# Second attention: its fills dealt out over eight steps in another order

## The diff under test

The fills of each step are listed anew: one `q` or one `o` in each of the eight steps, where the fourth had two and the third none. `pv`, `yt`, `nt` and `r` move beside them, and of the fills that lagged two batches (LATE 2) only the last `r` is left. The steps in which GpSimd adds the bias and issues the gathers (BIAS1_AT) and roots (ROOT1_AT), and in which VectorE sums (ADD_AT) and norms (NORM1_AT), move too, and ScalarE copies the next batch's keys after step 3 in place of step 5.

```diff
-FILLS1 = ((("q", 2), ("r", 1), ("nt", 3)),
-          (("q", 3), ("yt", 0), ("r", 2)),
-          (("pv", 2), ("yt", 1), ("pv", 3), ("yt", 2), ("r", 3)),
-          (("yt", 3), ("o", 0), ("q", 0)),
-          (("o", 1),),
-          (("o", 2), ("nt", 0)),
-          (("o", 3), ("nt", 1)),
-          (("q", 1), ("pv", 0), ("pv", 1), ("r", 0), ("nt", 2)))
+FILLS1 = ((("q", 2), ("r", 3)),
+          (("q", 3), ("pv", 2)),
+          (("pv", 3), ("yt", 0), ("o", 0)),
+          (("o", 1), ("yt", 1)),
+          (("o", 2), ("yt", 2), ("nt", 0)),
+          (("o", 3), ("yt", 3), ("r", 0), ("nt", 1)),
+          (("q", 0), ("pv", 0), ("r", 1), ("nt", 2)),
+          (("q", 1), ("pv", 1), ("r", 2), ("nt", 3)))
 FILL1_ORDER = [f for step in FILLS1 for f in step]
-LATE = {("nt", 3): 2, ("r", 1): 2, ("r", 2): 2, ("r", 3): 2, ("q", 2): 0, ("q", 3): 0, ("pv", 0): 0, ("pv", 1): 0, ("q", 0): -1,
-        ("q", 1): -1, ("yt", 0): -1, ("yt", 1): -1, ("yt", 2): -1, ("yt", 3): -1}
+LATE = {("r", 3): 2, ("q", 2): 0, ("q", 3): 0, ("pv", 0): 0, ("pv", 1): 0, ("q", 0): -1, ("q", 1): -1,
+        ("yt", 0): -1, ("yt", 1): -1, ("yt", 2): -1, ("yt", 3): -1}
 BEFORE_EXP = 2
 NORM3_AT = {4: 0, 5: 1, 6: 2, 7: 3}
-
-BIAS1_AT = {0: (2, 0), 1: (2, 1), 5: (2, 2), 6: (2, 3)}
-ADD_AT = {1: (2, 0), 2: (2, 1), 7: (2, 2), 0: (1, 3)}
-ROOT1_AT = {2: (2, 0), 3: (2, 1), 0: (1, 2), 1: (1, 3)}
-NORM1_AT = {3: (2, 0), 4: (2, 1), 1: (1, 2), 2: (1, 3)}
+KEYS_AT = 3
+
+BIAS1_AT = {4: (2, 0), 5: (2, 1), 7: (2, 2), 0: (1, 3)}
+ADD_AT = {6: (2, 0), 7: (2, 1), 0: (1, 2), 1: (1, 3)}
+ROOT1_AT = {0: (1, 0), 1: (1, 1), 2: (1, 2), 3: (1, 3)}
+NORM1_AT = {1: (1, 0), 2: (1, 1), 3: (1, 2), 4: (1, 3)}
...
-                        if s == 5 and 0 <= n + 1 < B:
+                        if s == KEYS_AT and 0 <= n + 1 < B:
                             keys(n + 1)
```

## The program it belongs to

```python
x = x + jnp.tanh(g_xattn[0]) * _L0_xattn_ref(...)
x = x + jnp.tanh(g_ffn[0]) * _L0_ffn_ref(_layernorm(x, axis=-1), ...)
x = x + jnp.tanh(g_xattn[1]) * _L1_xattn_ref(_layernorm(x, axis=-1), ctx_768, ...)   # this part
x = x + jnp.tanh(g_ffn[1]) * _L1_ffn_ref(_layernorm(x, axis=-1), ...)

def _L1_xattn_ref(x, y, wq, bq, wk, bk, wv, bv, wo, bo):
    q = (x @ wq + bq).reshape(B, SQ, N_HEADS, D_HEAD)
    k = (y @ wk + bk).reshape(B, SKV, N_HEADS, D_HEAD)
    v = (y @ wv + bv).reshape(B, SKV, N_HEADS, D_HEAD)
    scores = jnp.einsum('bqhd,bkhd->bhqk', q, k) / jnp.sqrt(jnp.asarray(D_HEAD, x.dtype))
    attn = jax.nn.softmax(scores, axis=-1)
    out = jnp.einsum('bhqk,bkhd->bqhd', attn, v).reshape(B, SQ, D_EMBED)
    return out @ wo + bo
```

## The kernel as it stood

| what | value |
|---|---|
| median of three runs | 3909.21 us |
| the profiled execution's own time | 3915.45 us |
| its span | 3913.7 us |
| TensorE (PE) busy over the span | 3687.4 us (94%) |
| VectorE (DVE) busy | 2914.7 us (74%) |
| ScalarE (ACT) busy | 1886.7 us (48%) |
| GpSimd (POOL) busy | 1103.2 us (28%) |
| mean granted TensorE clock | 0.971 |

### Its profile

How to read it: one execution, slowest core, us unless ns; L and a number is a source line. 1 busy time by engine, 2 the same in 40 slices (tenths; PEclk the granted TensorE clock), 3 DMA queues, 4 the chain that set the end, 5 groups by cost and what they waited for, 6 DMA issues and landing times. The chain is left out here.

```text
span 3913.7 us, 63024 instructions
## 1 busy us (share of the span) xinstructions
PE 3687.4 (94%) x22012; PEld 2948.3 (75%) x22012; DVE 2914.7 (74%) x4556; ACT 1886.7 (48%) x2672; POOL 1103.2 (28%) x1045
## 2 busy tenths in 40 slices
PE   7899999999889999999979999859999999999998
PEld 4556666666478889889965555559999999999998
DVE  5577766676668788787737887477888888888885
ACT  2555555565445555554425454214444444444443
POOL 2222211222001111111005665233334434433331
PEclk9999999999899999999989999869999999999999
DMA  4000001000248787786641231137777767776774
GB/s 164 29 32 14 30 33 35 32 8 22 81 163 277 244 283 250 258 279 207 205 145 52 76 97 55 43 99 219 229 234 237 237 211 237 235 238 208 237 238 129
DMA packets 387284, 597.36 MB, mean 153 GB/s; under 512 B 26592, under 2 KB 192544, under 8 KB 386849
## 3 DMA queue, kind: packets, MB, share of 16 engines
q1 hardware_dynamic: 352865, 522.21, 39.9%
q0 software_dynamic: 24864, 58.54, 6.9%
q10 hardware_dynamic: 9368, 14.33, 1.0%
HBM read 535.88 MB, written 59.12 MB: 152 GB/s over the span
## 5 line engine op out<-in xcount | busy, mean ns | idle before, releaser
L1550 PE MATMUL bank<-e_xh,e_WH 128*128 128x256 f32 x1984 | 563.5, 284 | 10.3 <-DVE e_xl L1417 10.3
L1386 DVE TENSOR_TENSOR e_all<-e_all_raw,e_WH 128x2048 fp32r<-128x2048 f32 x240 | 545.5, 2290 | 35.7 <-ACT e_WH L1380 35.5
L1550 PE MATMUL bank<-e_xl,e_WH 128*128 128x256 f32 x1984 | 562.4, 283 | 0.0
L1550 PE MATMUL bank<-e_xh,e_all 128*128 128x256 f32 x1984 | 562.4, 283 | 0.0
L1380 ACT ACTIVATE e_WH<-e_all_raw 128x2048 fp32r<-128x2048 f32 x240 | 458.1, 1910 | 153.2 <-DMA e_all_raw<-in_w 152.9
L1603 PE MATMUL bank<-e_WH,e_hh 128*128 128x512 f32 x1192 | 473.6, 397 | 0.0
L1603 PE MATMUL bank<-e_WH,e_hl 128*128 128x512 f32 x1192 | 468.4, 393 | 0.0
L1550 PEld LDWEIGHTS bank<-e_xh,e_WH 128*128 128x128 f32 x1984 | 379.3, 191 | 15.5 <-issue 10.9
L1550 PEld LDWEIGHTS bank<-e_xl,e_WH 128*128 128x128 f32 x1984 | 379.3, 191 | 0.9
L1550 PEld LDWEIGHTS bank<-e_xh,e_all 128*128 128x128 f32 x1984 | 379.3, 191 | 0.0
L1627 ACT ACTIVATE e_sil<-bank 128x256 f32<-128x256 f32 x248 | 95.3, 384 | 374.6 <-PE bank L1550 360.0
(11 more groups left out here) (390 smaller groups left out, 9309.7 us busy)
## 6 DMA issues: line engine op xcount, KB each, us to landing
e_all_raw<-in_w SPq DMA_DIRECT2D x320, 512.0 KB, 4.6
f_wl_raw<-in_w SPq DMA_DIRECT2D x120, 1024.0 KB, 5.9
e_all_raw<-in_w SPq DMA_DIRECT2D x80, 1024.0 KB, 5.4
e_rest_raw<-in_w SPq DMA_DIRECT2D x72, 1024.0 KB, 5.5
f_X<-in_x SPq DMA_DIRECT2D x32, 256.0 KB, 2.7
f_R<-in_x SPq DMA_DIRECT2D x32, 256.0 KB, 4.3
x<-f_R SPq DMA_DIRECT2D x32, 256.0 KB, 2.0
a_X<-x SPq DMA_DIRECT2D x32, 256.0 KB, 4.9
```

The source lines that it names most:

```text
L1386: dve.tensor_tensor(self.WL(p), self.raw(p), self.WH(p).bitcast(F32), ALU.subtract).then_inc(self.w_ready.sem, 1)
L1550: mm = nc.tensor.matmul(up[n % RING][:, q * ROWS:q * ROWS + ROWS], w, xx[:, c, :], start=(c == 0 and i == 0), stop=(c == DC - 1 and i == 2))
```

## On the chip

The kernel needs nearly the same time, 0.38% more.

The changed kernel takes 3925.4 us (median of seven runs, 3921.17 to 3932.21) against 3909.59 us for the kernel before; the ratio is 1.0038, with a 95% interval of 1.0028 to 1.0048. It is slower by about 15 us (15.8 by the medians, 14.9 by the ratio), where a gain of 6 to 7 us was forecast.

What follows compares the result with a forecast made beforehand. TensorE was taken to bound the second attention, so only its idle time could be won: 10 us of waits removed less 3 to 4 us of new ones, a gain of 6 to 7 us, to 3902.5 us, range 3892 to 3913.

Steps and rivals of the forecast that it cites:

- TensorE's old waits: Second attention: TensorE's 4.3 us wait for gate logits and about half of the other 11.3 us would go, 10 us.
- the first and last batches are chains that hardly change: Second attention, first and last batches: their time was taken to stay about as it was; no size given.
- what the steady batches would win: Second attention: 10 us of TensorE waits removed against 3 to 4 us of new ones, a gain of 6 to 7 us.
- named waits: Second attention: all waits listed for TensorE, put at 15.6 us, the largest 4.3, 3.6 and 1.2 us.
- forecast waits for sums: Seventh, eighth, first and second steps, where all four sums now lie: new waits of perhaps 3 to 4 us.
- TensorE sets the pace: Second attention: TensorE busy 52.2 and 52.7 us in two stretches of 54 us, so only its idle time can be won.
- The strongest slow side: Four batches with gathers: shares late on GpSimd, turns wait about 1.5 us each, VectorE falls behind: 3916 us; no separate chance.

## Review

### Why the prediction was wrong

The forecast was a gain of 6 to 7 us: about 10 us of TensorE's old waits gone, 3 to 4 us of new ones in their place, and the first and last batches as before. The kernel became about 15 us slower.

**The main cause.** The change moved one operation, the copying of a batch's keys on ScalarE, from the end of the sixth step to the end of the fourth. For the first batch this copy cannot start before the loads of keys, values and their bias are in, 27 to 28 us after the stage's first instruction. ScalarE goes through its work in the order of the program, so it stood still for 16.60 us with two turned inputs and both query projections of the first batch still to be emptied: the two turned inputs lay in their banks by 2035.4 us and were emptied from 2052.40 us on. TensorE stood idle for 18.27 us. The first score maximum came 44.9 us into the stage where it had come after 32.6: 12.3 us, as much as the whole stage grew in the two traces (515.3 to 527.6 us). With that one copy put back to behind the first projection the head took 32.3 us and the kernel 3916.36 us, a ratio of 1.0016 (1.0007 to 1.0025) to the kernel before instead of 1.0038: that alone is a little over half of the loss by these ratios. In the old kernel, moving only that copy ahead cost 0.43% (0.27% to 0.60%), there with three turned inputs behind it.

**The step that failed: "the first and last batches are chains that hardly change".** The sum had no term for the stage's head at all, and the moved key copy, though it stands in the diff, was not followed there. The trace of before already held the warning: in it the same copy waits 5.50 us for the same load, with only the second projection still to be emptied behind it. Nor did the other chains hold still: between the maxima the second batch took 4.5 us more and the last 3.0 us more, and the end behind the last maximum about 11 us less (50.8 to 39.5 us), a part of it because the granted clock there was 0.89 instead of 0.73.

**The second step that failed: what the steady batches would win.** The forecast took 10 us of old waits away and put 3 to 4 us of new ones in, in the steps with the sums. The old waits did go: logits no longer wait behind the emptying of the value products. But the new deal puts an output projection first in the fifth and sixth steps with two or three small fills behind it in the same step. The two PSUM banks alternate, so the second of those small fills wants the projection's bank, and VectorE empties that only after the step's sum of exponentials. That is 1.88 and 0.65 us in the batch read, 2.53 us in place of about 1.7 us before, and a batch took 58.27 us instead of 58.10. Over all 64 score steps TensorE's idle time, which the forecast took from 15.6 us down to about 9, rose to 25.6 us. (The prediction calls the 15.6 us named waits; the named ones sum to 15.2 us, which changes nothing in its argument.) The wait was in the fifth and sixth steps, and none of the forecast waits for sums showed in the batch read. With those small fills dealt ahead of the projection (and the first copy put back halfway) a batch took 56.65 us, 1.62 us less for 1.61 us less of waits, and the kernel 3898.87 us, 24.6 us below the run with the copy put back the same way alone. That run is 0.34% faster than the kernel before (0.21% to 0.46%), though its head still lost 7.5 us. So the even deal with these fills in another order is faster than the old one; the changed kernel's own order gave all of that back.

The Trainium skill, in "Perfetto Trace Analysis", section "Identifying Performance Opportunities", says that a gap that repeats on the engine that should be saturated can mean too little SBUF or PSUM for the next tile. The trace shows such a gap, a wait of 1.88 us for a PSUM bank at the same place of each of the four middle batches; but here the order of the fills on the same two banks was enough to bring the batch's waits from 2.53 to 0.92 us.

**What held.** TensorE sets the pace: 55.7 of 58.27 us busy after the change, at a granted clock of 1.00, and in a middle batch 1.61 us of its waits taken away made the batch 1.62 us shorter. The strongest slow side was put at 3916 us by shares coming late on GpSimd; that was not the way, since turns waited for GpSimd 2.1 us in the whole stage.

**What stays open.** With the first copy put back fully the kernel is still 0.07% to 0.25% slower than before, 3 to 10 us, while the profiled executions show a stage of 517.1 us against 515.3. The stage before held an end at a granted clock of 0.73; with the 47.9 us that the same end took in another run of the old order the gap would be 4.7 us, an estimate. Between the maxima the kernel with the copy put back took 445.3 us against 432.0, with the same new waits as the changed kernel, and about 1 us of it is one batch of 59.27 us at a granted clock of 0.97, such as the changed kernel has too. Whether the rest is the new waits less the shorter end, or lies in the later copies, or outside the stage (whose start alone stood 3.5 us apart in these two traces), no run told apart.

### What to carry to other kernels

When a table moves a step for all rounds of a loop, read the first round by itself: an operation that waits for a load holds everything that its engine has to do behind it, and steady rounds show nothing of that. When fills rotate through two banks, list for each fill which one is two places ahead, who empties it and what that engine does first; here it was enough to change the order so that no small fill stood two places behind a big one that a busy engine empties in the same step. An even share of work per step was no gain in itself.

### What the runs showed of the hardware that was not expected

The same VectorE operation has different durations by where it falls: the 128x512 norm of the result took 1019 ns on average in the batch before and 649 ns in the one after, as the groups of instructions show.

```profile
L2187 DVE TENSOR_SCALAR a_N<-a_X,a_mv,a_rstd 128x512 f32<-128x512 f32 x4 | 4.1, 1019 | 1.0 <-POOL a_rstd L1932 0.8
```

```profile
L2188 DVE TENSOR_SCALAR a_N<-a_X,a_mv,a_rstd 128x512 f32<-128x512 f32 x4 | 2.6, 649 | 0.0
```

VectorE was thus busy 48.39 us a batch instead of 50.93, and the batch was no shorter; in the run with the other order it was busy 51.13 us in a batch that was 1.62 us shorter. What lengthens these operations was not tried. In the timelines of these two batches each of the three long norms (1.50 us twice before, 0.96 us once after) coincides with an addition of a 128x512 tile on GpSimd: one of 1.50 us starts at 2256.18 us, beside an addition from 2256.13 to 2257.39 us. The short ones (0.54 to 0.56 us) touch such an addition for at most 0.3 us. No run put this to the test.
